# First row group of A by halves of two row tiles, its x behind A's first block

## What was changed

The first row group's loads of A other than its first block are split in halves of two row tiles: first, for columns groups 1 to 3, rows 0 to 255 with the columns 0 to 255 across the diagonal, then the other halves. The batches take the same order (`ORDER`), degrees and scales are taken for units of rows (two tiles, two tiles, then four, four, four), and the first group's x is loaded right behind A's first block, with its statistics ahead of VectorE's first add. The first product begins at slot 14 instead of 20, leaves two slots empty ahead of its fifth row tile, and the mirrors of the first group move: the first block's come three slots after their batch, the others of that group two a slot from slot 13 on. The number of slots falls from 84 to 80.

```diff
-LAG_M, LAG_X = 6, 20
+LAG_M, LAG_X = 6, 14
...
+        HALF = QT // 2
+        ORDER = [(0, i) for i in range(QT)]
+        ORDER += [(q, HALF * w + i) for w in range(2) for q in range(1, NQ) for i in range(HALF)]
+        ORDER += [(q, i) for q in range(NQ, len(PAIRS)) for i in range(QT)]
...
+        def landed(n):
+
+            q, i = ORDER[n]
+            g, h = PAIRS[q]
+            return (a_in[q] if g == h or g > 0 or i < HALF else a_rest_in[q]), (16 if g == h else 32)
+
+        def pair_added(q):
+            return max(n for n in range(BATCHES) if ORDER[n][0] == q) + 1
...
+        UNITS = [(0, HALF), (HALF, QT)] + [(QT * g, QT * g + QT) for g in range(1, NQ)]
...
+        def rows_added(u):
+            return max(n for n in range(BATCHES) if UNITS[u][0] <= batch(n)[0] < UNITS[u][1]) + 1
...
+        def mirror_at(k):
+            return k + 3 if k < QT else LAG_X - 1 + (k - QT) // 2 if k < QT * NQ else k + LAG_M
...
+        def first_at(t):
+            return LAG_X + FIRST * t + (2 if t >= QT else 0)
+
+        SLOTS = first_at(NT - 1) + FIRST
...
-            for q, (g, h) in enumerate(PAIRS):
+            def half_in(q, h, w):
+
+                rows, cols_ = slice(HALF * w, HALF * w + HALF), slice(HALF * w * P, (HALF * w + HALF) * P)
+                sp.dma_start(S[:, rows, h * D:(h + 1) * D],
+                             adj[cols_, h * D:(h + 1) * D].rearrange("(t p) c -> p t c", p=P)).then_inc((a_in, a_rest_in)[w][q], 16)
+                sp.dma_start(S[:, QT * h:QT * h + QT, cols_],
+                             adj[h * D:(h + 1) * D, cols_].rearrange("(t p) c -> p t c", p=P)).then_inc((a_in, a_rest_in)[w][q], 16)
+
+            block_in(0, 0, 0)
+            sp.dma_start(H0[:, 0:QT, :], x_t[:, 0:QT, :]).then_inc(x_in0[0], 16)
+            for w in range(2):
+                for h in range(1, NQ):
+                    half_in(PAIRS.index((0, h)), h, w)
+            for q, (g, h) in list(enumerate(PAIRS))[NQ:]:
                 block_in(q, g, h)
...
-                pe.wait_ge(s_added, n if g == h else n - n % QT + QT)
+                pe.wait_ge(s_added, n if g == h else pair_added(n // QT))
...
-            for n in range(LAG_X + FIRST * NT):
-                if LAG_M <= n < BATCHES + LAG_M:
-                    mirror(n - LAG_M)
+            for n in range(SLOTS):
+                for k in mirrors_at(n):
+                    mirror(k)
                 if n == LAG_X:
                     pe.wait_ge(m_ready, DT)
-                if n >= LAG_X:
-                    first_tile((n - LAG_X) // FIRST, (n - LAG_X) % FIRST)
+                for t in range(NT):
+                    if first_at(t) <= n < first_at(t) + FIRST:
+                        first_tile(t, n - first_at(t))
                 if n < BATCHES:
                     forward(n)
...
             def scaled_hi(t):
                 act.wait_ge(h0_ready, t + 1)
-                act.wait_ge(g_scale_ready, t // QT + 1)
+                act.wait_ge(g_scale_ready, unit(t) + 1)
...
-            STATS_AT = (8, 20, 30, 34)
-            DEGREES_AT = tuple(max(rows_added(g) - 1, QT * own(g) + QT - 1 + LAG_M) for g in range(NQ))
+            for t in range(QT):
+                stats0(t)
+            STATS_AT = (23, 31, 36)
+            DEGREES_AT = tuple(max(rows_added(u) - 1, QT * own(t0_ // QT) + QT - 1 + LAG_M if t0_ >= QT else 0)
+                               for u, (t0_, t1_) in enumerate(UNITS))
...
```

More of the change, by code:

```diff
@@ L212, in build @@
         a_in = [sem(f"a_in{q}") for q in range(NQ * (NQ + 1) // 2)]
+        a_rest_in = [sem(f"a_rest_in{q}") for q in range(NQ)]
         x_in0 = [sem(f"x_in0_{g}") for g in range(NQ)]
@@ L269, in build @@
         BATCHES = QT * len(PAIRS)
+        HALF = QT // 2
+        ORDER = [(0, i) for i in range(QT)]
+        ORDER += [(q, HALF * w + i) for w in range(2) for q in range(1, NQ) for i in range(HALF)]
+        ORDER += [(q, i) for q in range(NQ, len(PAIRS)) for i in range(QT)]
         def batch(n):
-            (g, h), i = PAIRS[n // QT], n % QT
+            q, i = ORDER[n]
+            g, h = PAIRS[q]
             return QT * g + i, QT * h + i if g == h else QT * h, QT * h + QT
+        def landed(n):
+            q, i = ORDER[n]
+            g, h = PAIRS[q]
+            return (a_in[q] if g == h or g > 0 or i < HALF else a_rest_in[q]), (16 if g == h else 32)
+        def pair_added(q):
+            return max(n for n in range(BATCHES) if ORDER[n][0] == q) + 1
         def mirror_of(n):
@@ L286, in own, with unit, rows_mirrored, mirrors_at @@
             return PAIRS.index((g, g))
[L288 to L293, removed]
-        MIRRORS = mirrors(BATCHES)
+        UNITS = [(0, HALF), (HALF, QT)] + [(QT * g, QT * g + QT) for g in range(1, NQ)]
+        def unit(t):
+            return next(u for u, (t0_, t1_) in enumerate(UNITS) if t0_ <= t < t1_)
+        def rows_added(u):
+            return max(n for n in range(BATCHES) if UNITS[u][0] <= batch(n)[0] < UNITS[u][1]) + 1
+        def rows_mirrored(u):
+            return mirrors(QT * own(UNITS[u][0] // QT) + QT)
+        MIRRORS = mirrors(BATCHES)
+        def mirror_at(k):
+            return k + 3 if k < QT else LAG_X - 1 + (k - QT) // 2 if k < QT * NQ else k + LAG_M
+        def mirrors_at(n):
+            return [k for k in range(1, BATCHES) if mirror_at(k) == n]
+        def first_at(t):
+            return LAG_X + FIRST * t + (2 if t >= QT else 0)
+        SLOTS = first_at(NT - 1) + FIRST
         def three(pe_out, hi_l, lo_l, hi_r, lo_r, first, last):
@@ L469, in forward @@
                 t, c0_, c1_ = batch(n)
-                g, h = PAIRS[n // QT]
-                if n % QT == 0:
-                    pe.wait_ge(a_in[n // QT], 16 if g == h else 32)
+                pe.wait_ge(*landed(n))
                 if n >= 2:
@@ L721, in first_hi @@
                 if t % QT == 0:
-                    act.wait_ge(s_added, rows_added(t // QT))
-                    act.wait_ge(mirrored, rows_mirrored(t // QT))
+                    act.wait_ge(s_added, QT)
+                    act.wait_ge(mirrored, mirrors(t + QT))
                 if t >= 2:
@@ L742, in _ @@
                 nc.scalar.activation(by_tile(M_raw[:, a, :]), by_feature(Z[a][:, :]), ACT.Copy, scale=SCALE).then_inc(m_ready, 1)
[L744 to L752, removed]
+            for n in range(SLOTS):
+                for k in mirrors_at(n):
+                    mirror(k)
+                for t in range(NT):
+                    if n == first_at(t) - 6:
+                        first_hi(t)
+                    if n == first_at(t) - 4:
+                        scaled_hi(t)
             def u_hi(m, j):
@@ L1006, in add @@
                 t, c0_, c1_ = batch(n)
-                g, h = PAIRS[n // QT]
-                if n % QT == 0:
-                    dve.wait_ge(a_in[n // QT], 16 if g == h else 32)
+                h = PAIRS[ORDER[n][0]][1]
+                dve.wait_ge(*landed(n))
                 dve.wait_ge(t0_done, n + 1)
@@ L1015, in add, with degrees, scales @@
                                                accum_out=row_parts[:, t, h:h + 1]).then_inc(s_added, 1)
[L1017 to L1028, removed]
+            def degrees(u):
+                rows = slice(*UNITS[u])
+                dve.wait_ge(s_added, rows_added(u))
+                dve.wait_ge(mirrored, rows_mirrored(u))
+                nc.vector.tensor_reduce(deg[:, rows], row_parts[:, rows, :], AX, ALU.add).then_inc(deg_ready, 1)
+                dve.wait_ge(deg_ready, u + 1)
+                nc.vector.tensor_scalar(deg_min[:, rows], deg[:, rows], 0.5, TINY, ALU.mult, ALU.max).then_inc(deg_min_ready, 1)
+            def scales(u):
+                rows = slice(*UNITS[u])
+                dve.wait_ge(rstd0_ready, UNITS[u][0] // QT + 1)
+                nc.vector.scalar_tensor_tensor(pos_rstd[:, rows], deg[:, rows], 0.0, rstd0[:, rows], ALU.is_gt, ALU.mult)\
                     .then_inc(pos_rstd_ready, 1)
-                dve.wait_ge(dpow_ready, g + 1)
-                dve.wait_ge(pos_rstd_ready, g + 1)
-                nc.vector.tensor_tensor(g_scale[:, four], dpow[:, four], pos_rstd[:, four], ALU.mult).then_inc(g_scale_ready, 1)
+                dve.wait_ge(dpow_ready, u + 1)
+                dve.wait_ge(pos_rstd_ready, u + 1)
+                nc.vector.tensor_tensor(g_scale[:, rows], dpow[:, rows], pos_rstd[:, rows], ALU.mult).then_inc(g_scale_ready, 1)
             def first_lo(t):
@@ L1047, in _ @@
                     nc.vector.tensor_tensor(w_lo(n, e), w_tile(n, e), w_hi(n, e).bitcast(f32), ALU.subtract).then_inc(w_lo_ready, 1)
-            STATS_AT = (8, 20, 30, 34)
-            DEGREES_AT = tuple(max(rows_added(g) - 1, QT * own(g) + QT - 1 + LAG_M) for g in range(NQ))
-            for n in range(LAG_X + FIRST * NT):
+            for t in range(QT):
[3 more added lines that the diff above has]
+                               for u, (t0_, t1_) in enumerate(UNITS))
+            for n in range(SLOTS):
                 if n < BATCHES:
```

(24 more changed lines are left out.)

## The computation

```python
def ln(x):                                   # eps 1e-5
    return (x - mean(x)) / sqrt(var(x) + eps)

h = maximum(ln(x), 0)                        # x (2048, 512), adj (2048, 2048), f32
S = (adj + adj.T) * 0.5 + eye(2048)
deg = sum(S, axis=1)
dinv = where(deg > 0, deg ** -0.5, 0)
x = x + adj @ (dinv[:, None] * S * dinv[None, :]) @ h
h = maximum(ln(x), 0)
q, k, v = h @ W_q.T + b_q, h @ W_k.T + b_k, h @ W_v.T + b_v
z = where(q @ k.T / sqrt(512) * adj == 0, -10000, q @ k.T / sqrt(512) * adj)
return x + relu(softmax(z, axis=1) @ v)
```

## Baseline

| | before |
|---|---|
| time, median of 3 runs (lowest, highest) | 855.08 us (854.62, 855.22) |
| the profiled execution's own time | 854.23 us |
| its span | 852.4 us |
| PE busy | 837.4 us (98%) |
| DVE, ACT, POOL busy | 546.2, 259.2, 91.2 us |
| DMA of A's 16 blocks into S | 1024 KB each |
| DMA of x into H | 4 of 1024 KB each |
| chain that ended last | PE 91%, SP queue 4%, DMA 2%, DVE 2%, POOL 1% |

### One profiled run, no edit

The page is one execution under the profiler, slowest core; times in us unless marked ns, Lnnn a source line. Parts: engine busy times, 40 slices in busy tenths (PEclk is TensorE's granted clock), DMA queues, the critical chain, the costliest instruction groups (busy, mean ns, idle before and its releaser), DMA issues.

```text
span 852.4 us, 11452 instructions
## 1 busy us (share of the span) xinstructions
PE 837.4 (98%) x3818; PEld 703.8 (83%) x3818; DVE 546.2 (64%) x1029; ACT 259.2 (30%) x512; POOL 91.2 (11%) x63
## 2 busy tenths in 40 slices
PE   7799999999999999999999999999999999999998
PEld 6787888888888888888899988888888888888886
DVE  2787433335678888888555676566664666566674
ACT  3555432222342222222213132322222222312242
POOL 0468000000012222222200000000000000000000
PEclk9999999999999999999999999999999999999999
DMA  9990000234076989995220365525555455515571
GB/s 340 386 385 26 0 1 14 59 96 114 15 149 133 169 169 170 169 169 117 70 92 0 53 145 122 108 61 122 122 108 100 82 119 120 123 68 120 123 109 50
DMA packets 180277, 100.11 MB, mean 117 GB/s; under 512 B 139152, under 2 KB 149136, under 8 KB 178064
## 3 DMA queue, kind: packets, MB, share of 16 engines
q1 hardware_dynamic: 171600, 95.71, 49.0%
q10 hardware_dynamic: 8640, 3.94, 1.9%
HBM read 69.47 MB, written 9.44 MB: 93 GB/s over the span
## 4 chain that ended last, share of the span: by engine, by line
PE 91%; SPq 4%; DMA 2%; DVE 2%; POOL 1%; issue 0%; ACTq 0%; ACT 0%
PE bank L301 30%; PE bank L299 30%; PE bank L300 30%; SPq L310 3%; DMA S<-in_adj 2%; POOL H L1449 1%; SPq L324 1%; DVE S L1014 0%; DVE bn L997 0%; SPq L315 0%; PE bank L496 0%; PE bank L478 0%; POOL dpow L1455 0%; DVE ring_lo L1036 0%; DVE G_lo L1041 0%
## 5 line engine op out<-in xcount | busy, mean ns | idle before, releaser
L299 PE MATMUL bank<-G_hi,ring_hi 128*128 128x512 f32 x256 | 101.9, 398 | 0.4 <-DVE G_lo L1041 0.4
L301 PE MATMUL bank<-G_hi,ring_lo 128*128 128x512 f32 x256 | 99.8, 390 | 0.0
L299 PE MATMUL bank<-U,ring_hi 128*128 128x512 f32 x256 | 99.7, 389 | 0.0
L300 PE MATMUL bank<-G_lo,ring_hi 128*128 128x512 f32 x256 | 99.7, 389 | 0.0
L301 PE MATMUL bank<-HT,q_T 128*128 128x512 f32 x256 | 99.6, 389 | 0.0
L299 PE MATMUL bank<-HT,q_T 128*128 128x512 f32 x256 | 99.6, 389 | 0.0
L300 PE MATMUL bank<-HT,q_T 128*128 128x512 f32 x256 | 99.6, 389 | 0.0
L300 PE MATMUL bank<-U,ring_hi 128*128 128x512 f32 x256 | 99.6, 389 | 0.0
L301 PE MATMUL bank<-U,ring_lo 128*128 128x512 f32 x256 | 99.6, 389 | 0.0
L299 PE MATMUL bank<-V,ring_hi 128*128 128x512 f32 x256 | 99.6, 389 | 0.0
L300 PE MATMUL bank<-V,ring_hi 128*128 128x512 f32 x256 | 99.6, 389 | 0.0
(11 more groups left out here) (141 smaller groups left out, 1473.0 us busy)
## 6 DMA issues: line engine op xcount, KB each, us to landing
S<-in_adj SPq DMA_DIRECT2D x16, 1024.0 KB, 14.4
prob<-in_adj SPq DMA_DIRECT2D x15, 1024.0 KB, 4.8
P_blk<-prob SPq DMA_DIRECT2D x60, 256.0 KB, 6.8
A_blk<-in_adj SPq DMA_DIRECT2D x56, 256.0 KB, 5.4
H<-in_x SPq DMA_DIRECT2D x4, 1024.0 KB, 14.5
x_in<-in_x SPq DMA_DIRECT2D x16, 256.0 KB, 2.6
x_scratch<-x_out SPq DMA_DIRECT2D x16, 256.0 KB, 2.0
x_in<-x_scratch SPq DMA_DIRECT2D x16, 256.0 KB, 2.7
```

What stands on the lines that cost most here:

```text
L299: nc.tensor.matmul(pe_out, hi_l, hi_r, start=first, stop=False)
L300: nc.tensor.matmul(pe_out, hi_l, lo_r, start=False, stop=False)
L301: return nc.tensor.matmul(pe_out, lo_l, hi_r, start=False, stop=last)
```

## On the chip

Run time went up by 0.54%.

| | before | after |
|---|---|---|
| time, median (lowest, highest) | 855.11 us (854.62, 857.41), 6 runs | 859.60 us (858.66, 860.53), 6 runs |
| ratio to before, 95% interval | | 1.0054 (1.0043 to 1.0064) |
| profiled execution's own time; its span | 854.23; 852.4 us | 860.28; 858.5 us |
| PE, DVE, ACT, POOL busy | 837.4, 546.2, 259.2, 91.2 us | 839.7, 547.8, 259.2, 91.7 us |
| mean granted TensorE clock | 1.000 | 0.998 |

The account below looks back on a forecast made before the run. TensorE was taken to bound the kernel, the gain being its idle time alone: 10 us earlier start less some 6.3 us of later work leaves 3.9, less about 1 us, giving 852.2 us, range 850.5 to 854.3.

Parts of the forecast that it names:

- PE should stay fed: Behind the first product's start: TensorE wants about 1.6 us a slot, a batch arrives every 1.36 us; a 0.40 us wait may stay.
- the first product starts much earlier: At the kernel's start: first product at about 31 us, 10 us earlier, after two forwards and four mirrors at 0.43 us each.
- what the early start is worth: First product's start 10 us earlier, less some 6.3 us for six forwards and seven mirrors left for later: 3.9 us gained.
- the price of the halves: Loads across the diagonal: 3 MB in 1 KB runs may slow the stream; about 1 us off, with VectorE's statistics and ScalarE's mirrors.
- The strongest objection: Halved loads: 1 KB runs at half rate, first product some 8 us later than hoped, mid-product stalls, 856.5 us; slower overall 0.09.

## Review

### Why the prediction was wrong

**The main cause.** The kernel became 4.5 us slower because the change set the statistics of the second row group at slot 23, where they had stood at slot 20, while its scale stayed due at slot 28: five slots instead of eight. In these five slots VectorE came to the scale 6.9 us after GpSimd had the first statistics (59.64 and 52.77 us); GpSimd needs 10.1 us from there (four tiles centred at 2.03 us each and two powers at 1.0 us). VectorE stood in front of the scale and ScalarE in front of the scaling that uses it, each with its next add or mirror copy behind that wait in program order (they began at 62.98 and 63.79 us). TensorE needed the mirror copies: it was idle for 3.58 us from 61 us on, and it then ran for some 3.4 us at the lower clock. The number that shows it: with these statistics moved back to slot 19 and nothing else, the changed kernel took 855.4 us instead of 859.6, and with those of the last two groups moved up as well 854.65, the time of the kernel before beside it. In the other direction, the kernel before with its own statistics moved from slot 20 to 24 went from 854.65 us to 857.2.

**The step that failed: "PE should stay fed".** To judge whether TensorE has work all the time once the first product runs, the prediction compared only TensorE's 1.6 us a slot with the stream's 1.36 us a batch, and found no stall behind the start of the first product. It mentioned VectorE's statistics ahead of the first add and two mirrors a slot, but not that the later groups' statistics had new slots, nor how long GpSimd takes between them and the scale. Both could be read: the new slots 23, 31 and 36 stood in the diff, and the trace of the kernel before had GpSimd's centring and power chain from 44.4 to 55.5 us, with only 0.32 us of room ahead of its last power. From about the start of the first product to 96 us TensorE's idle time rose from 0.9 to 6.8 us.

**Right: the first product starts much earlier.** Forecast at about 31 us, measured 33.51 us (32.65 with the statistics of all later groups moved up), before 41.26. It was 2.5 and 1.7 us late: in the second of these kernels the second half of column group 2 was waited for until 29.27 us and not 28.6, and the two forwards and four mirrors behind it took 3.4 us instead of 2.6.

**Too large: what the early start is worth.** A gain of 3.9 us was forecast: 10 us of earlier start, less 6.3 us of work left for later. With the statistics of all later groups moved up the start came 8.6 us earlier, and this kernel took 1.0000 of the time before (0.9990 to 1.0010). Its trace shows why. From the start of the first product to that of its sixteenth row tile TensorE was busy for 67.30 us, where the kernel before has 60.22: the work left for later is 7.1 us and not 6.3. It was also idle for 1.2 us more (2.13 instead of 0.88 us). That leaves 0.3 us, the distance between the two starts of the sixteenth row tile (102.1 and 102.4 us). As ends of matmuls are modelled, short waits may be counted in the busy time; what makes the 0.8 us beyond the forecast wasn't tried, nor what this kernel would take with the early start and whole loads.

**Right in kind: the price of the halves.** A loss for 1 KB runs was named, and about 1 us taken off for several things together. The kernel before with halved loads alone lost 1.1 us (ratio 1.0013, 1.0004 to 1.0023), and the stream, 386 to 388 GB/s with whole loads, ran at 365 GB/s meanwhile. The two sizes agree partly by luck, as the 1 us stood for VectorE's statistics and ScalarE's mirrors too. The strongest objection, runs of 1 KB at half the rate, was the wrong one. The Trainium skill, "DMA: Bandwidth & Descriptors", section "Specifications", puts the smallest transfer for the full rate at 512 B; by it these runs of 1 KB would cost nothing. The measurement differs, by some 6% of the rate, and it decides; whether the shorter runs or the greater number of transfers take it wasn't tried.

**Not foreseen: the clock.** Behind the wait of 3.58 us the starts of 512-column matmuls lay 0.42 us apart for a while, then 0.23 again, with a granted clock of 0.73 in the stretch from 64 to 68 us and of 0.50 from 66 to 69 us: 1.2 instead of 2.4 GHz, at a price of 1.6 us in this execution. The Trainium skill, "TensorE: Matmul & The Clock Gate", section "Part 1: The HAM clock gate", gives 426.7 and 215.7 ns from start to start of such matmuls at these two rates; the trace agrees at the lower one with 0.42 us, and its 0.23 us at the higher one is a little longer. Of the changed kernel's six timed executions, the four with a mean clock of 0.997 or 0.998 took 859.6 to 860.5 us, the two with 1.000 took 858.7 and 858.8.

### What to carry to other kernels

When a list of slots is shifted, check every chain that crosses to an engine outside the list: here the slots between statistics and scale must be worth more time than GpSimd needs from one to the other (they were worth 6.9 us, and it needed 10.1). A late value costs more than its own wait when other work is queued behind the instruction that waits for it, since that stops too, and in this kernel the stop of TensorE cost clock on top. Work moved to a later slot by an early start isn't saved; count the idle time that disappears in the whole stretch, not how far the start moves.

### What the runs showed of the hardware

GpSimd takes 2.0 us to centre and clip one tile of 128 by 512 in f32, and 1.0 to 1.5 us for a power of 128 by 4, so a power of four columns costs at least half as much as a whole tile of 512. Between 10 and 60 us the stream from HBM ran at 382 to 391 GB/s in the kernel before, with runs of 2 KB, and between 19 and 32 us at 364 to 374 in the kernels where half of the bytes went in runs of 1 KB. In the changed kernel an idle time of TensorE of 3.58 us was followed by 3.4 us at half clock, which began 1.3 us after the work had started again.
